# Mixture-of-experts block: GpSimd's transfers spaced by a longer memset, gather buffers taken in order, last unit finished by blocks, second half in passes of 4, 2 and 2 sequences

**Trace summary.** How to read it: one execution, slowest core, us unless ns; L and a number is a source line. 1 busy time by engine, 2 the same in 40 slices (tenths; PEclk the granted TensorE clock), 3 DMA queues, 4 the chain that set the end, 5 groups by cost and what they waited for, 6 DMA issues and landing times. The chain is left out here.

```text
span 671.0 us, 18790 instructions
## 1 busy us (share of the span) xinstructions
PE 528.1 (79%) x5866; PEld 482.5 (72%) x5866; DVE 412.7 (62%) x1218; ACT 319.7 (48%) x703; POOL 297.2 (44%) x499
## 2 busy tenths in 40 slices
PE   2136899993899889898999859989789999989500
PEld 1125799893788878677888749878789899879500
DVE  4845975221678789588897848859786443333311
ACT  5433754441484566654656615854645344334100
POOL 1270356666540550565405655046005555525543
PEclk9999999998799999998999959999799999999955
DMA  8943234442221221222211133111112324322311
GB/s 287 325 143 99 84 112 147 136 134 67 76 77 41 64 72 49 73 64 63 78 49 45 53 99 83 44 60 49 57 34 77 100 81 127 85 64 72 86 52 43
DMA packets 89016, 59.57 MB, mean 89 GB/s; under 512 B 10208, under 2 KB 82656, under 8 KB 88928
## 3 DMA queue, kind: packets, MB, share of 16 engines
q1 hardware_dynamic: 55248, 29.97, 15.3%
q0 software_dynamic: 8192, 16.79, 8.9%
q10 hardware_dynamic: 25488, 11.61, 5.9%
HBM read 28.65 MB, written 29.69 MB: 87 GB/s over the span
## 5 line engine op out<-in xcount | busy, mean ns | idle before, releaser
L694 POOL DMA_INDIRECT rows_in<-parts,slot x128 | 132.5, 1035 | 232.9 <-DVE h L1084 136.4
L1084 DVE TENSOR_TENSOR h<-sil,pb 128x512 f32<-128x512 f32 x177 | 120.9, 686 | 145.8 <-PE pb L1201 59.3
L1215 PE MATMUL py<-ffn_w,h 128*128 x1416 | 199.0, 284 | 13.6 <-ACT yrow L753 12.4
L1215 PEld LDWEIGHTS py<-ffn_w,h 128*128 128x128 f32 x1416 | 175.3, 195 | 20.0 <-issue 13.9
L1201 PE MATMUL pa<-rT,ffn_w 128*128 128x128 f16 (+1 forms) x1752 | 152.7, 234 | 36.8 <-DVE h L1084 26.0
L708 POOL DMA_INDIRECT yg<-rows_out,slot x128 | 123.8, 968 | 130.3 <-issue 53.6
L1201 PEld LDWEIGHTS pa<-rT,ffn_w 128*128 x1752 | 124.9, 100 | 52.6 <-issue 41.1
L1201 PE MATMUL pb<-rT,ffn_w 128*128 128x128 f16 (+1 forms) x1752 | 157.1, 233 | 0.1
L1201 PEld LDWEIGHTS pb<-rT,ffn_w 128*128 x1752 | 124.4, 99 | 7.6 <-issue 0.3
L768 ACT ACTIVATE sil<-pa 128x512 f32<-128x512 f32 x177 | 105.4, 595 | 42.6 <-PE pa L1201 32.8
L748 ACT ACTIVATE rT<-pT 128x512 f16<-128x512 f16 (+1 forms) x112 | 56.8, 508 | 92.5 <-PE pT L1188 81.2
(11 more groups left out here) (155 smaller groups left out, 442.0 us busy)
## 6 DMA issues: line engine op xcount, KB each, us to landing
rows_out<-yrow ACTq DMA_DIRECT2D x177, 64.0 KB
rin<-rows_in SPq DMA_DIRECT2D x65, 128.0 KB
rows_in<-zrow SPq DMA_DIRECT2D x34, 128.0 KB
shared<-in_w SPq DMA_DIRECT2D x16, 256.0 KB, 7.0
rin<-rows_in SPq DMA_DIRECT2D x47, 64.0 KB
rows_in<-zrow SPq DMA_DIRECT2D x2, 1472.0 KB, 12.2
xres<-in_x SPq DMA_DIRECT2D x4, 512.0 KB, 5.7
ffn_w<-in_w SPq DMA_DIRECT2D x8, 256.0 KB
```

What stands on the lines that cost most here:

```text
L694: pool.indirect_dma_start(rows_in[g][:], bass.IndirectOffsetOnAxis(ap=slot[:, c, at:at + 1], axis=0), parts[:, at, :], None).then_inc(s_sc ...
L1084: dve.tensor_tensor(h[:, t % RING, :], sil[:, t % 2, :], pb[t % 2][:], ALU.mult).then_inc(s_h, 1)
L1215: mm = pe.matmul(py[:], h[:, step % RING, at:at + T], w, start=(c == 0), stop=(c == FC - 1))
```

**Starting point.**

| what | before |
|---|---|
| measured time, median of three | 674.68 us |
| profiled execution's own time | 672.78 us |
| its span in the trace | 671.0 us |
| mean granted TensorE clock | 0.946 of full |
| busy: PE (matmul), PEld (weight load) | 528.1 us, 482.5 us |
| busy: DVE (VectorE), ACT (ScalarE), POOL (GpSimd) | 412.7, 319.7, 297.2 us |
| PE busy in 510 to 580 us, in 640 to 671 us | 67.44 of 70, 0 of 31 |

**Computes.**

```python
x = x + 0.5 * ffn(layernorm(x))     # first half: experts
x = x + time_mix(layernorm(x))      # k, v, r projections, a scan over the 512 tokens, output projection
x = x + 0.5 * ffn(layernorm(x))     # second half: experts, same weights

def ffn(x):                          # x (8, 512, 128), w1, w3 (8, 128, 512), w2 (8, 512, 128)
    weights, experts = top_k(softmax(x @ gate_w), 2)
    weights = weights / weights.sum()
    for i in range(8):
        h = silu(x @ w1[i]) * (x @ w3[i])
        out += (h @ w2[i]) * where(experts == i, weights, 0).sum()
```

**Patch.** The second half is split differently: before, passes of 2+2, 2+1 and 1 sequences, now 2+2, 2 and 2. All in all the tiles stay 177. Before, 115 of them were alone and 62 paired; now 93 and 84. GpSimd's scheduled transfers are no longer gated by a tile; the memset after each one writes 544 bytes a partition instead of 64, into four buffers in turn, and the wait for earlier memsets reaches four back. There are three gather buffers, taken in the order of the gathers, in place of two by unit. The last unit is gathered, combined and written block by block, each block with a semaphore of its own. The build-time clock has slightly other constants, so the order of the small steps changes too.

```diff
-SECOND = ((2, 2), (2, 1), (1,))
+SECOND = ((2, 2), (2,), (2,))
...
+GSLOTS = 3
...
-PACE = 64
+PACE = 544
+PACES = 4
...
-UP, TURN, DOWN, COPY_T, COPY_Y, SILU, H = 0.67, 0.055, 0.92, 0.3, 0.28, 0.6, 0.69
-HOP, LAND, SEND, LOAD = 0.1, 4.0, 1.1, 3.0
+UP, UP_ALONE, TURN, DOWN, COPY_T, COPY_Y, SILU, H = 0.66, 0.73, 0.055, 0.9, 0.3, 0.28, 0.6, 0.69
+HOP, LAND, SEND, LOAD = 0.1, 4.5, 1.1, 3.0
...
-SPACE = 1.6
+SPACE = 1.72
...
+GATHERS = [p[2:] for p in PLAN if p[1] == "gather"]
...
-        yg = sb("yg", [P, UG, TOPK, JU, D])
+        yg = sb("yg", [P, GSLOTS, TOPK, JU, D])
...
+                    if (run, b) == GATHERS[-1]:
+                        for j in range(JU):
+                            sp.wait_ge(s_lastc, j + 1)
+                            sp.dma_start(ov[:, js, :][:, j, :], xres[:, js, :][:, j, :]).then_inc(s_out, 16)
+                        return
...
-                if (j, c) == (0, 0):
-                    before = [p[1:] for p in PLAN if p[1] == "gather" and p[3] == b]
-                    at_b = before.index(("gather", run, b))
-                    if at_b:
-                        pool.wait_ge(s_comb, count(("combine",), ("combine", before[at_b - 1][1], b)))
+                n = GATHERS.index((run, b))
+                if (j, c) == (0, 0) and n >= GSLOTS:
+                    pool.wait_ge(s_comb, count(("combine",), ("combine", *GATHERS[n - GSLOTS])))
...
-            for sent, (gate, name, *one) in enumerate(TRANSFERS):
-                wait(pool, s_h, gate)
-                wait(pool, s_pace, sent)
+            for sent, (_, name, *one) in enumerate(TRANSFERS):
                 if name == "scatter":
                     scatter(*one)
                 else:
                     gather(*one)
-                pool.memset(pace[:], 0).then_inc(s_pace, 1)
+                wait(pool, s_pace, sent - PACES + 1)
+                pool.memset(pace[:, sent % PACES, :], 0).then_inc(s_pace, 1)
...
+            def combine_last(run, b):
...
+                for j in range(JU):
+                    xj = xres[:, js, :][:, j, :]
+                    dve.wait_ge(s_last[j], 16 * TOPK)
+                    for c in range(TOPK):
+                        ins = dve.scalar_tensor_tensor(xj, yg[:, slot_, c, j, :],
+                                                       wts[:, c, u * JU + j:u * JU + j + 1], xj, ALU.mult, ALU.add)
+                        if c == 0:
+                            link(ins)
+                    ins.then_inc(s_lastc, 1)
```

More of the change, by code:

```diff
@@ L187, in tile @@
         q, half, _ = TILE_OF[t]
-        up1 = max(self.free["pe"], self.rT[q] + HOP, self.h.get(t - 2, 0.0) + HOP) + UP
+        up = UP if paired(t) else UP_ALONE
+        up1 = max(self.free["pe"], self.rT[q] + HOP, self.h.get(t - 2, 0.0) + HOP) + up
         if t > SKEW:
@@ L191, in tile @@
         turned = self.turn(q + 1, up1) if t + 1 < TILES and TILE_OF[t + 1][1] == 0 else up1
-        up3 = turned + UP
+        up3 = turned + up
         silu = max(self.free["act"], up1 + HOP) + SILU
@@ L311, in ask, with in_use @@
         waiting.append([due, at, name, run, [(b, j, c) for b in units for j in range(JU) for c in range(TOPK)]])
+    def in_use(run, unit):
+        order = [p[2:] for p in plan if p[1] == "gather"]
+        n = order.index((run, unit))
+        return n >= GSLOTS and "combine" not in gathered[order[n - GSLOTS]].ends
     def send(tile, until):
         while True:
-            now = [w for w in waiting if w[1] <= until and not (w[2] == "gather" and any(
-                c.next() == "combine" for c in chains if c.unit == w[4][0][0] and gathered.get((c.run, c.unit)) is c
-                and c.run < w[3]))]
+            now = [w for w in waiting if w[1] <= until and not (w[2] == "gather" and in_use(w[3], w[4][0][0]))]
             at = max([free["pool"]] + [min((w[1] for w in now), default=until)])
@@ L445, in macaron_kernel @@
         zrow = sb("zrow", [P, 2 * D], F16)
-        pace = sb("pace", [P, PACE], U8)
+        pace = sb("pace", [P, PACES, PACE], U8)
         e_desc = sb("e_desc", [P, JG, E])
@@ L558, in macaron_kernel @@
         s_yst = [sem(f"y_stored{i}") for i in range(YSLOTS)]
-        s_gat = [sem(f"gathered{b}") for b in range(UG)]
+        s_gat = [sem(f"gathered{i}") for i in range(GSLOTS)]
+        s_last = [sem(f"last_gathered{j}") for j in range(JU)]
+        s_lastc = sem("last_combined")
         s_comb = sem("combined")
@@ L665, in _ @@
             last_steps(step)
-            sp.wait_ge(s_out, 16 * B)
+            sp.wait_ge(s_out, 16 * (B - 1 + JU))
         @block.gpsimd
@@ L702, in gather @@
                         pool.wait_ge(s_yst[k], 16 * len(range(k, PEND[run], YSLOTS)))
-                if (j, c) == (0, 0):
-                    before = [p[1:] for p in PLAN if p[1] == "gather" and p[3] == b]
-                    at_b = before.index(("gather", run, b))
-                    if at_b:
-                        pool.wait_ge(s_comb, count(("combine",), ("combine", before[at_b - 1][1], b)))
+                n = GATHERS.index((run, b))
+                if (j, c) == (0, 0) and n >= GSLOTS:
+                    pool.wait_ge(s_comb, count(("combine",), ("combine", *GATHERS[n - GSLOTS])))
                 pool.indirect_dma_start(
-                    yg[:, b, c, j, :], None, rows_out[SET[run]][0:PASS_STEPS[PASS[run]] * T, :],
-                    bass.IndirectOffsetOnAxis(ap=slot[:, c, at:at + 1], axis=0)).then_inc(s_gat[b], 16)
+                    yg[:, n % GSLOTS, c, j, :], None, rows_out[SET[run]][0:PASS_STEPS[PASS[run]] * T, :],
+                    bass.IndirectOffsetOnAxis(ap=slot[:, c, at:at + 1], axis=0)).then_inc(
+                        s_last[j] if n + 1 == len(GATHERS) else s_gat[n % GSLOTS], 16)
             def every(run, units):
@@ L1088, in combine @@
                 u, js = units(run, b)
-                runs = [p[2] for p in PLAN if p[1] == "gather" and p[3] == b]
-                dve.wait_ge(s_gat[b], 16 * TOPK * JU * (runs.index(run) + 1))
+                n = GATHERS.index((run, b))
+                dve.wait_ge(s_gat[n % GSLOTS], 16 * TOPK * JU * (n // GSLOTS + 1))
                 for c in range(TOPK):
@@ L1093, in combine @@
                         xj = xres[:, js, :][:, j, :]
-                        ins = dve.scalar_tensor_tensor(xj, yg[:, b, c, j, :], wts[:, c, u * JU + j:u * JU + j + 1],
-                                                       xj, ALU.mult, ALU.add)
+                        ins = dve.scalar_tensor_tensor(xj, yg[:, n % GSLOTS, c, j, :],
+                                                       wts[:, c, u * JU + j:u * JU + j + 1], xj, ALU.mult, ALU.add)
                     if c == 0:
@@ L1099, in combine @@
                 dve.wait_ge(s_comb, count(("combine",), ("combine", run, b)))
+            def combine_last(run, b):
+                u, js = units(run, b)
+                slot_ = (len(GATHERS) - 1) % GSLOTS
+                for j in range(JU):
[3 more added lines that the diff above has]
+                        ins = dve.scalar_tensor_tensor(xj, yg[:, slot_, c, j, :],
+                                                       wts[:, c, u * JU + j:u * JU + j + 1], xj, ALU.mult, ALU.add)
+                        if c == 0:
+                            link(ins)
+                    ins.then_inc(s_lastc, 1)
             def step(name, run, b):
@@ L1106, in step @@
                 if name == "combine":
-                    combine(run, b)
+                    (combine_last if (run, b) == GATHERS[-1] else combine)(run, b)
                 if name in ("stats", "mstats"):
```

**Outcome.** Change in run time: -5.8%.

The changed kernel takes 635.27 us (median of four, 634.39 to 636.13) against 674.69 us: a ratio of 0.942, 95% interval 0.939 to 0.944.

The account below looks back on a forecast made before the run. The prediction took a serial tail behind TensorE to set the end. Tail 6.9, pairing 2.3 and routing 1.5 less 1.0 for contention gave 9.7 us, from 674.7 to 665.0 us, range 656 to 673.

Parts of the forecast that it names:

- What the tail would give: Behind the last row store: tail falls from 39.0 to 32.1 us with 16 gathers instead of 24 ahead, 6.9 us off.
- holes: In GpSimd's gather queue in the tail: 2 us allowed on top of 30.1, making 32.1 us.
- Pairing 22 tiles: Up matmuls ahead of the tail: 1.79 us a tile alone, 1.68 in pairs, so 2.3 us less.
- one routing run fewer: Ahead of the tail: one routing run with its expert loads and counts goes, perhaps 1.5 us off.
- the term for the gates and the memset: GpSimd's queue: missing gates bring nothing directly; the longer memset stands in for the old gap behind the semaphore.
- 1.0 us back for its contention: The longer memset on GpSimd: its contention gives back 1.0 us of the gains.
- a delay of `h`: VectorE's h multiplies: 0.1 us on each of 177 tiles costs 18 us, ending at 683; about one in ten, shared with worse clock.

**Why the prediction was wrong.**

The forecast was 9.7 us less; it became 39.4 us less.

**The main cause, outright.** The time went down because GpSimd's queue of scatters and gathers runs faster and is no longer held back. Before, a transfer started every 1.89 us, and each had to pass a tile's gate; after, every 1.70 us with no gates. With the gates alone taken out the old kernel took 634.4 us, as much as the whole change brought (635.3 against 674.7). With the new spacing but the gates kept it took 652.7, with the new spacing and no gates 644.3. All the rest of the change brought the last 9.0 us, from 644.3 to 635.3.

**What the tail would give: the size was right, the reason wrong, and that was luck.** I forecast that the tail behind the last row store would shrink from 39.0 to 32.1 us because 16 gathers instead of 24 stand ahead of the last pass's own. It measured 31.8. For the tail of the changed kernel alone the picture held: no gather was left over when the last store went out, and 2.6 us until the first gather, 18.8 for fifteen pitches, 2.5 to land and 0.7 for the last block's combine stand where I had 3, 18.8, 2.6 and 0.7. The write and what follows took 7.1 us where I had 5, and the queue had none of the holes for which I had allowed 2. But as a gain of the split it was wrong. With the old split put back into the changed kernel the tail was 28.9 us, so the new split lengthens it by 2.9 us. The new spacing alone, in the old kernel, took it from 39.0 to 32.5, with five gathers instead of eight left over behind the last store. The rest of the change (the third gather buffer, the last unit by blocks, the clock's constants) made that 28.9. No run separates them, but the traces point to the third buffer: with two, the last unit's gathers stood 4.2 us for a combine, with three they didn't, and from the last gather's start to the end it is 10.4 us with blocks and without. The sum came out right because gains that I had left out covered for a loss that I had counted as a gain.

**Pairing 22 tiles and one routing run fewer: near in sum, the pairing too large.** I had 2.3 + 1.5 = 3.8 us, and the split alone brought the last store 4.9 us forward. But pairing gave only 0.6 of it: in the changed kernel the up matmuls take 306.8 us with the old split and 306.2 with the new. The 22 tiles cost 39.3 us alone and 38.7 in pairs, 1.76 each, not the 1.68 of the tiles that had been paired before; why is open. The other 3 of the 3.6 us between the kernels before and after (309.8 to 306.2) came without the split. What the missing routing run gave was not measured by itself. With the longer tail against it, 1.6 us remain of the split in the measured time.

**The step that failed** was the term for the gates and the memset: nothing for the missing gates, because TensorE hardly waits for GpSimd, and nothing for the pitch, because the longer memset stands in for the old gap behind the semaphore. These two terms of nothing measured 29.8 us. Two readings in them were wrong. First, TensorE did wait for GpSimd, through VectorE: 26.0 us stood in the profile as a wait for VectorE's `h`, 13.5 of them one stop, and behind that stop VectorE itself waited 13.1 us for the gathers of a combine. VectorE's 63.3 us of waiting for gathers stood in the page of the old kernel, and the forecast had no term for them. With only the plan's assumed pitch raised from 1.60 to the true 1.89 us, the stop went and the old kernel took 660.8 us, 13.2 less. Second, the 0.75 us of idle time between a memset and the next transfer, which most of the 232 spaced transfers pay, were not what the memset replaces one for one. They were 0.28 us once the gate's wait was gone; in the changed kernel the gap is 0.17 and the memset 0.57 us where it was 0.17, together 0.18 us less a transfer. In the last eight transfers of the old kernel, with neither gate nor memset between them, the gap was 0.30 us: that is the pitch of 1.25 which I used for the tail, and it should have raised the question.

Faster transfers count in several places: the first combine (the start of `h` at tile 40 was 18.2 us earlier in the changed kernel, and at tile 46 still 14.2), later combines (VectorE's wait for gathers fell from 63.3 to 22.1 us in all), and the gathers left over ahead of the tail. At the scatters ahead of a run's first tile they count for little between these two kernels: TensorE's wait for rows was 13.0 us and became 11.7. With the plan's pitch raised in the old kernel and the queue left slow it was 24.4. After the stop in the old kernel, in which TensorE was idle for 13.5 us, the granted clock of the next 16 us was 0.84 of full, that is partly at the lower level of 1.2 GHz; in the changed kernel it was 1.00 there.

**The longer memset.** I counted 1.0 us back for its contention and named a delay of `h` as the way to a slower kernel. By tile 16, ahead of any gather, the new spacing alone had cost 0.7 us; over the whole kernel its cost was not separated. The `h` multiplies did not slow down: 686 ns before, 685 after. Other operations of VectorE did: a tensor_scalar over 128x512 went from 496 to 704 ns. With the new spacing alone in the old program VectorE's busy time rose from 412.7 to 422.9 us. The groups of before and after:

```profile
L1136 DVE TENSOR_SCALAR shared<-shared,wdec 128x512 f32<-128x512 f32 x8 | 4.0, 496 | 0.1
```

```profile
L1165 DVE TENSOR_SCALAR shared<-shared,wdec 128x512 f32<-128x512 f32 x8 | 5.6, 704 | 0.1
```

When the memset was widened again, from 573 to 758 ns, two tensor_scalars of 128x8 in the stretch from 84 to 113 us took 1232 ns each instead of 398, tile 16 came 3.6 us later and the kernel took 657.0 us. By the Trainium skill's page "SBUF — State Buffer", section "Who interferes with whom", VectorE and GpSimd share a port pair that whoever issues first holds for its whole instruction; a tensor_scalar can take it, a tensor_tensor doesn't contend with an operation that only writes. These durations agree in the main: tensor_scalars grew with the memset, and the two-input multiply of `h` did not. Not each of them grew: of the three tensor_scalars over 128x512 one took 417 ns with the memset of 758 ns and 686 with that of 573, which fits a hold that depends on when the two meet; that was not tested.

**What stays open.** The old kernel without gates has both a faster pitch (1.41 us) and a short memset (167 ns); the new spacing has 1.70 and 573. Which of the two makes the 10 us between them was not separated, and neither was which part of buffers, block-wise end and clock constants brings the 7.4 us from 644.3 to 636.9 (the change without the new split). In the traces of the two, whose spans differ by 6.3 us, 3.6 are in the tail and 2.7 ahead of the last store. Whether the new split and the last unit by blocks still help on top of the old kernel without gates wasn't tried.

**What to carry to other kernels.**

When engines run an order that was laid out at build time, compare the plan's durations with the trace: a transfer that was planned at 1.60 us and took 1.89 let VectorE wait 13.1 us after some forty of them. Look at short idle gaps that repeat hundreds of times ahead of the same kind of instruction, and compare them with the same instruction elsewhere without its waits: a second wait ahead of one transfer cost 0.47 us each time, though what it waited for had long happened. And of an engine off the critical path ask who stands behind it through a third engine.

**What the runs showed of the hardware.**

- Two semaphore waits ahead of one indirect transfer on GpSimd gave 0.75 us of idle time, one wait 0.28 us with a memset of 64 bytes just ahead, and none or a gate alone 0.17 us with a memset of 544 bytes; with neither wait nor memset between the transfers it was 0.30 us. The instruction count fell by 215 or 216 for 232 transfers when one of the two waits went or moved to the memset, and 210 semaphore instructions of 17 ns went from GpSimd's queue, so nearly every second wait was an instruction of its own.
- A memset of 64 bytes a partition on GpSimd took 167 to 169 ns in the mean, of 544 bytes 573 ns, of 770 bytes 758 ns; an indirect transfer of 128 rows held GpSimd for 0.97 to 1.04 us in the mean, in each of the kernels (the longest single one 1.97 us).
- A longer memset on GpSimd went with longer tensor_scalars on VectorE: for 512 columns 496 ns with a memset of 169 ns and 704 with one of 573; for 8 columns, in the stretch from 84 to 113 us, 172 ns with a memset of 169 ns, 398 with 573 and 1232 with 758. The `h` multiply, with one operand in PSUM, stayed at 685 to 689 ns.
